# Node stage of a graph layer in 49 steps of 1024 nodes, with the scaled h kept in PSUM

**Profile.** How to read it: one execution, slowest core, us unless ns; L and a number is a source line. 1 busy time by engine, 2 the same in 40 slices (tenths; PEclk the granted TensorE clock), 3 DMA queues, 4 the chain that set the end, 5 groups by cost and what they waited for, 6 DMA issues and landing times.

```text
span 904.7 us, 16114 instructions
## 1 busy us (share of the span) xinstructions
PE 727.8 (80%) x3602; PEld 497.0 (55%) x3602; DVE 753.2 (83%) x1597; ACT 709.1 (78%) x1570; POOL 564.9 (62%) x602
## 2 busy tenths in 40 slices
PE   1477787877788868887887518999999999999996
PEld 1345554554456545554654305666666666666664
DVE  5799999988888998898898814888888888888887
ACT  0587877778767786678677217999999999999997
POOL 7777777777777777777777017655555555555530
PEclk9999889888888888889889658999999999999998
DMA  6234444444444544444443132433333344344431
GB/s 110 51 85 119 110 110 117 96 104 123 96 96 98 123 101 96 99 117 107 96 94 97 48 96 72 118 111 113 107 112 111 108 112 113 108 111 112 109 92 46
DMA packets 157189, 91.44 MB, mean 101 GB/s; under 512 B 71338, under 2 KB 147748, under 8 KB 157156
## 3 DMA queue, kind: packets, MB, share of 16 engines
q1 hardware_dynamic: 131890, 64.54, 25.2%
q0 software_dynamic: 18880, 25.73, 14.4%
q10 hardware_dynamic: 6392, 0.90, 0.6%
HBM read 52.31 MB, written 38.79 MB: 101 GB/s over the span
## 4 chain that ended last, share of the span: by engine, by line
ACT 22%; issue 11%; DVE 7%; PE 5%; POOL 3%; DMA 2%; DVEq 0%; ACTq 0%; SPq 0%; POOLq 0%
ACT below L1098 7%; ACT e_msg L1080 6%; DVE row_out L849 4%; ACT z_sq L1085 4%; POOL x_src L496 3%; ACT o_t L1103 3%; ACT z_log L1108 2%; PE psum L966 2%; DMA seg_rows<-mrg,cut_at 1%; PE psum L914 1%; DVE state L737 1%; PE psum L974 1%; DVE z_var L841 1%; PE psum L916 0%; PE psum L958 0%
## 5 line engine op out<-in xcount | busy, mean ns | idle before, releaser
L496 POOL DMA_INDIRECT x_src<-in_x_dram,src_idx x368 | 348.9, 948 | 112.2 <-issue 108.3
L519 POOL DMA_INDIRECT log_d<-seg_rows,pair_row x196 | 186.8, 953 | 154.2 <-DVE o_sum L825 106.7
L1045 ACT ACTIVATE row_out<-psum,eps_col 128x1024 f32<-128x1024 f32 x49 | 54.6, 1115 | 112.4 <-PE psum L922 112.3
L1064 ACT ACTIVATE off_p<-node_ids,minus_p 128x128 bf16<-128x128 bf16 x392 | 119.0, 386 | 25.3 <-DVE mid_int L614 25.3
L914 PE MATMUL psum<-ident,attr 128*128 128x128 f32 x392 | 104.2, 358 | 21.4 <-DMA x_src<-in_x_dram,src_idx 21.4
L966 PE MATMUL psum<-below,mean_w 128*128 128x512 f32 x196 | 110.1, 644 | 11.0 <-ACT below L1098 4.7
L816 DVE SCALAR_TENSOR_TENSOR e_msg<-psum,b_c,e_exp 128x512 f32<-128x512 f32 x98 | 73.6, 751 | 49.9 <-ACT e_exp L1093 49.7
L958 PE MATMUL psum<-w_t,e_msg 128*128 128x64 f32 x784 | 109.1, 282 | 1.7 <-ACT e_msg L1080 1.7
L974 PEld LDWEIGHTS psum<-o_t,w_t 128*128 128x128 f32 x392 | 74.9, 191 | 52.5 <-issue 46.4
L958 PEld LDWEIGHTS psum<-w_t,e_msg 128*128 128x128 f32 x784 | 95.7, 192 | 13.5 <-ACT e_msg L1080 1.9
L974 PE MATMUL psum<-o_t,w_t 128*128 128x256 f32 x392 | 101.6, 382 | 0.5 <-ACT o_t L1103 0.5
(11 more groups left out here) (173 smaller groups left out, 1469.8 us busy)
## 6 DMA issues: line engine op xcount, KB each, us to landing
seg_rows<-row_out SPq DMA_DIRECT2D x98, 256.0 KB, 2.7
x_src<-in_x_dram SPq DMA_DIRECT2D x97, 128.0 KB, 2.0
out_dram<-row_out SPq DMA_DIRECT2D x97, 128.0 KB, 1.8
attr<-in_edge_attr_dram SPq DMA_DIRECT2D x91, 128.0 KB
x_src<-in_x_dram,src_idx POOLq DMA_INDIRECT x368
log_d<-seg_rows,pair_row POOLq DMA_INDIRECT x196
attr<-in_edge_attr_dram ACTq DMA_DIRECT2D x6, 128.0 KB
x_src<-in_x_dram,src_slot POOLq DMA_INDIRECT x24
```

The lines of the kernel that those rows point to most:

```text
L496: nc.gpsimd.indirect_dma_start(out=x_src[:, slot, k, half, :], out_offset=None, in_=x, in_offset=bass.IndirectOffsetOnAxis(ap=which, axis= ...
L519: nc.gpsimd.indirect_dma_start(out=agg[:, j % 4, 2 * q:2 * q + 2, :].rearrange("p k c -> p (k c)"), out_offset=None, in_=seg_rows[0:NO_ROW ...
L1064: ins = a.activation(off_p[:, 2 * k + half, :], node_ids[:, :], ACT.Abs, bias=minus_p[:, bass.ds(h.j * G + k, 1), half])
```

**Timings so far.**

| what | before |
|---|---|
| time, median of 3 runs | 907.42 us (906.49 to 907.52) |
| the profiled execution's own time | 906.51 us |
| its span in the profile | 904.7 us |
| TensorE matmul busy | 727.8 us, 80% |
| VectorE busy | 753.2 us, 83% |
| ScalarE busy | 709.1 us, 78% |
| GpSimd busy | 564.9 us, 62% |
| first gather of the node stage (L519) | at 540.51 us of the span |

**Computes.**

```python
# x (50000, 64); src, dst (50000,), sorted by dst; edge_attr_64 (50000, 64); all f32 / i32
msg = relu(x[src] + edge_attr) + EPS
m = segment_max(msg, dst)
e = exp(msg - m[dst])
alpha = e / segment_sum(e, dst)[dst]
agg = segment_sum(alpha * msg, dst)          # edge stage ends here
out = agg + x                                # node stage: 50000 nodes
h = out @ W1.T + b1                          # 64 -> 128
h = relu(layer_norm(h) * g1 + be1)           # over the 128 features
y = h @ W2.T + b2                            # 128 -> 64
return layer_norm(x + y)                     # over the 64 features
```

**Modification.** A step of the node stage takes 1024 nodes instead of 512, so there are 49 steps instead of 98; GpSimd makes four gathers per step instead of two. The transposed sum fills a whole PSUM bank, and W1 is multiplied by two products over 64 rows each (rows 0 to 63 and 64 to 127) instead of two over 128 rows of which half were zeros. VectorE writes the scaled h back into its two PSUM banks, ScalarE's relu reads it there and writes SBUF. h has two buffers of two banks instead of four of one, the averaged squares two banks, y one bank instead of two halves. On VectorE the sum of rows for the next step comes first in the order, and the operations of each engine's step are in a new order with fewer steps of depth. The tables that lead from nodes to rows are rebuilt for eight nodes per partition; the node stage's buffers lie in other tiles of the edge stage.

```diff
+K = 8
+NODES = P * K
+PAIRS = K // 2
...
-        w1_t = sb("w1_t", [P, 2, P])
+        w1_t = sb("w1_t", [P, P])
...
-        ot_ps = psum[:, 0, 0:2 * P]
-        h_ps = psum[:, 1:5, :].rearrange("p s (r n) -> p s r n", r=2)
-        var_ps = psum[:, 5, :]
-        y_ps = psum[:, 6:8, 0:G * C]
+        ot_ps = psum[:, 0, :]
+        h_ps = psum[:, 1:5, :].rearrange("p (s h) n -> p s h n", h=2)
+        var_ps = psum[:, 5:7, :]
+        y_ps = psum[:, 7, :]
...
                 wait(pool, o_summed, j - 3)
                 pool.sem_inc(gathers_open, 1)
-                for q in range(2):
+                for q in range(PAIRS):
                     nc.gpsimd.indirect_dma_start(
...
@@ -808,38 +814,36 @@
             v.tensor_scalar(mrg[0:C, 15:16], mrg[0:C, 14:15], mrg[0:C, 12:13], EPS, ALU.mult, ALU.add).then_inc(m_dve, 1)
             def nodes(slot):
-                s = slot.step(-3)
-                if s:
-                    dve.wait_ge(hinv_made, s.j + 1)
-                    wait(dve, y_made, s.j - 1)
-                    v.scalar_tensor_tensor(h_n[:, s.slot % 2].rearrange("p r q n -> p r (q n)"), h_ps[:, s.slot % 4],
-                                           b1_c[:, 0:1], inv[:, s.slot % 2], ALU.add, ALU.mult).then_inc(h_scaled, 1)
-                s = slot.step(0)
-                if s:
-                    dve.wait_ge(agg_here[s.slot], 32 * s.turn + 32)
+                s = slot.step(1)
+                if s:
+                    dve.wait_ge(agg_here[s.slot], 16 * PAIRS * s.turn + 16 * PAIRS)
                     dve.wait_ge(x_here[s.slot], 16 * s.turn + 16)
                     wait(dve, o_turned, s.j - 1)
                     v.tensor_tensor(o_sum[:, s.slot % 2], agg[:, s.slot % 4], x_in[:, s.slot], ALU.add).then_inc(o_summed, 1)
+                s = slot.step(-2)
+                if s:
+                    dve.wait_ge(hinv_made, s.j + 1)
+                    v.scalar_tensor_tensor(h_ps[:, s.slot % 2], h_ps[:, s.slot % 2], b1_c[:, 0:1], inv[:, s.slot % 2],
+                                           ALU.add, ALU.mult).then_inc(h_scaled, 1)
                 s = slot.step(-4)
                 if s:
+                    dve.wait_ge(z_squared, s.j + 1)
+                    wait(dve, zlog_made, s.j - 1)
+                    v.tensor_reduce(z_var[:, s.slot % 2, :], z_sq[:, s.slot % 2], AX_X, ALU.add).then_inc(zvar_made, 1)
+                s = slot.step(-3)
+                if s:
                     dve.wait_ge(y_made, s.j + 1)
-                    v.tensor_tensor(z[:, s.slot % 4], y_ps[:, s.slot % 2].rearrange("p (k c) -> p k c", k=G),
+                    v.tensor_tensor(z[:, s.slot % 4], y_ps.rearrange("p (k c) -> p k c", k=K),
                                     x_in[:, s.slot], ALU.add).then_inc(z_made, 1)
                     dve.wait_ge(z_made, s.j + 1)
                     v.tensor_reduce(z_sum[:, s.slot % 2, :], z[:, s.slot % 4], AX_X, ALU.add).then_inc(z_summed, 1)
                     dve.wait_ge(z_summed, s.j + 1)
                     v.scalar_tensor_tensor(z[:, s.slot % 4], z_sum[:, s.slot % 2, :].rearrange(
-                        "p (k a) -> p k a", a=1).broadcast_to((P, G, C)), -1.0 / C, z[:, s.slot % 4],
+                        "p (k a) -> p k a", a=1).broadcast_to((P, K, C)), -1.0 / C, z[:, s.slot % 4],
                         ALU.mult, ALU.add).then_inc(z_centered, 1)
-                s = slot.step(-5)
-                if s:
-                    dve.wait_ge(z_squared, s.j + 1)
-                    wait(dve, zlog_made, s.j - 1)
-                    v.tensor_reduce(z_var[:, s.slot % 2, :], z_sq[:, s.slot % 2], AX_X, ALU.add).then_inc(zvar_made, 1)
-                s = slot.step(-6)
+                s = slot.step(-4)
                 if s:
                     dve.wait_ge(zinv_made, s.j + 1)
@@ -847,9 +851,9 @@
                     if not t.known or t.j >= 0:
                         dve.wait_ge(out_stored[t.slot], 16 * t.turn + 16)
                     v.tensor_tensor(res[:, s.slot % 4], z[:, s.slot % 4], z_inv[:, s.slot % 2, :].rearrange(
-                        "p (k a) -> p k a", a=1).broadcast_to((P, G, C)), ALU.mult).then_inc(normed, 1)
-            pipeline(dve, nodes, NB, R, 0, 6, back=6 + 4)
+                        "p (k a) -> p k a", a=1).broadcast_to((P, K, C)), ALU.mult).then_inc(normed, 1)
+            pipeline(dve, nodes, NB, R, 1, 4, back=4 + 4)
         @block.tensor
         def _(pe):
@@ -948,42 +952,42 @@
             pe.wait_ge(weighed, NI)
             def nodes(slot):
-                s = slot.step(-4)
-                if s:
-                    wait(pe, z_made, s.j - 1)
-                    t.matmul(y_ps[:, s.slot % 2], ones_b[:, :], b2_part[:, :, :].rearrange("p k c -> p (k c)"),
-                             start=True, stop=False, skip_group_check=True)
-                    pe.wait_ge(h_relu, s.j + 1)
-                    for k in range(G):
-                        ins = t.matmul(y_ps[:, s.slot % 2, k * C:(k + 1) * C], h_n[:, s.slot % 2, k % 2, k // 2, :],
-                                       w2_t[:, :], start=False, stop=(k == G - 1), skip_group_check=True)
-                    ins.then_inc(y_made, 1)
-                s = slot.step(-2)
-                if s:
-                    pe.wait_ge(sq_made, s.j + 1)
-                    wait(pe, hlog_made, s.j)
-                    t.matmul(var_ps, mean_w[:, :], sq[:, s.slot % 2].rearrange("p r n -> p (r n)"),
-                             start=True, stop=True).then_inc(var_made, 1)
-                s = slot.step(-1)
-                if s:
-                    pe.wait_ge(o_copied, s.j + 1)
-                    wait(pe, h_scaled, s.j - 3)
-                    for half in range(2):
-                        ins = t.matmul(h_ps[:, s.slot % 4, half, :], w1_t[:, half, :],
-                                       o_t[:, s.slot % 2].rearrange("p q n -> p (q n)"), start=True, stop=True)
-                    ins.then_inc(h_made, 1)
                 s = slot.step(0)
                 if s:
                     pe.wait_ge(o_summed, s.j + 1)
                     wait(pe, o_copied, s.j)
-                    for q in range(2):
+                    for q in range(PAIRS):
                         ins = t.transpose(ot_ps[:, q * P:(q + 1) * P],
                                           o_sum[:, s.slot % 2, 2 * q:2 * q + 2, :].rearrange("p k c -> p (k c)"), ident[:, :])
                     ins.then_inc(o_turned, 1)
-            pipeline(pe, nodes, NB, R, 0, 6)
+                s = slot.step(-3)
+                if s:
+                    wait(pe, z_made, s.j)
+                    t.matmul(y_ps, ones_b[:, :], b2_part[:, :].rearrange("p (a c) -> p a c", a=1).broadcast_to((3, K, C)),
+                             start=True, stop=False, skip_group_check=True)
+                    pe.wait_ge(h_relu, s.j + 1)
+                    for k in range(K):
+                        ins = t.matmul(y_ps[:, k * C:(k + 1) * C], h_n[:, s.slot % 2, k % 2, k // 2 * P:(k // 2 + 1) * P],
+                                       w2_t[:, :], start=False, stop=(k == K - 1), skip_group_check=True)
+                    ins.then_inc(y_made, 1)
+                s = slot.step(-1)
+                if s:
+                    pe.wait_ge(sq_made, s.j + 1)
+                    wait(pe, hlog_made, s.j)
+                    for half in range(2):
+                        ins = t.matmul(var_ps[:, half, :], mean_w[:, :], sq[:, s.slot % 2, half, :], start=True, stop=True)
+                    ins.then_inc(var_made, 1)
+                s = slot.step(0)
+                if s:
+                    pe.wait_ge(o_copied, s.j + 1)
+                    wait(pe, h_relu, s.j - 1)
+                    for half in range(2):
+                        ins = t.matmul(h_ps[:, s.slot % 2, half, :], w1_t[half * C:half * C + C, :],
+                                       o_t[half * C:half * C + C, s.slot % 2, :], start=True, stop=True)
+                    ins.then_inc(h_made, 1)
+            pipeline(pe, nodes, NB, R, 0, 3)
         @block.scalar
         def _(act):
@@ -1073,35 +1076,27 @@
             pipeline(act, edges, NI, RE, 3, 2)
             def nodes(slot):
-                s = slot.step(-3)
-                if s:
-                    act.wait_ge(h_scaled, s.j + 1)
-                    hv = h_n[:, s.slot % 2].rearrange("p r q n -> p (r q n)")
-                    a.activation(hv, hv, ACT.Relu, bias=vecs[:, 2:3], scale=vecs[:, 1:2]).then_inc(h_relu, 1)
-                s = slot.step(-5)
+                s = slot.step(-1)
+                if s:
+                    act.wait_ge(h_made, s.j + 1)
+                    wait(act, var_made, s.j - 1)
+                    a.activation(sq[:, s.slot % 2], h_ps[:, s.slot % 2], ACT.Square, bias=b1_c[:, 0:1]).then_inc(sq_made, 1)
+                s = slot.step(0)
+                if s:
+                    act.wait_ge(o_turned, s.j + 1)
+                    wait(act, h_made, s.j - 1)
```

(98 more changed lines are left out.)

44 lines of the change are left out of this document (22 added, 22 removed).

**Outcome.** The kernel now needs 5.5% less time.

The changed kernel takes 856.58 us, the median of four runs (852.68 to 860.3), against 906.95 us for the kernel before beside it: a ratio of 0.9447, 95% interval 0.9388 to 0.9506. The profiled execution took 852.99 us with a span of 851.2 us. The four times fall into two pairs, near 853 and near 860 us; only an execution of the shorter pair has a trace, so what parts them stays open.

The account below looks back on a forecast made before the run. TensorE alone was to bound the node stage at 6.6 us per 1024 nodes: 22 us less over 49 steps, 8 us more for filling and draining, so 14 us less, 893 us, between 866 and 912 us.

Parts of the forecast that it names:

- The sum: Node stage: 49 steps of 6.6 us against 98 of 3.52 us, 22 us less; filling and draining 8 us more; 893 us.
- TensorE's need: Node stage: 6.82 us busy per 1024 nodes, less about 0.2 us for one bias product, leaves 6.6 us; TensorE bounds alone.
- ScalarE was to hold the step: Node stage, if the 64-row products overlap: ScalarE's 5.9 us per 1024 nodes is the limit; with some waits near 866 us.
- "a little": ScalarE's narrow activations: a small unsized saving beside about 0.23 us for each of four wide ones; 5.9 instead of 6.9 us.
- The overlap: TensorE's two 64-row products run at once: about 1 us of 2.06 us per 1024 nodes goes; one chance in three.
- The term for filling and draining: Ends of the node-stage pipeline: twice as wide steps cost 8 us more, some sixteen last-block operations each about 0.4 us longer.
- The way to the slower side: Fewer h and y buffers may stop the chain overlapping: 7.3 us steps add 13 us, near 928 us; slower: 0.20.
- TensorE's term: The node-stage step set by TensorE alone at 6.6 us per 1024 nodes: 49 steps are 323 us.

**Why the prediction was wrong.**

I forecast 893 us, between 866 and 912 us, and 856.58 us was measured: the direction was right, the gain more than three times the forecast one. The main cause of the gain is that the step of the node stage fell from 7.04 to 5.67 us per 1024 nodes, because both engines that could hold it lost work together: ScalarE by wider activations, TensorE by two 64-row products that run side by side. With the 128-row products put back in the changed kernel it took 880.11 us; with ScalarE's wide activations cut in two it took 888.03 us; with the 64-row products alone in the kernel before, still in steps of 512, it took 904.80 us beside 905.71 us. Neither half is worth the whole, and the second, alone, gained next to nothing.

Two steps of the prediction failed. The sum rested on TensorE's need, put at 6.6 us per 1024 nodes from its busy time; it is 5.67 us, 0.42 us less because the need was mis-sized and 0.51 us less because the two 64-row products overlap, which the sum left out. And the range ended at 866 us because, even with that overlap, ScalarE was to hold the step with 5.9 us and some waits; it kept up with 5.67 us.

**ScalarE set the pace before, and saved more than I put.** I put its need at about 5.9 us per 1024 nodes: 0.23 us saved by each of four wide activations and "a little" by the narrow ones. Its timeline of one step of 512 before (square L1098, copy L1103, small logarithm and exponential L1108 and L1111, relu L1080, row square L1085, wide logarithm and exponential L1091 and L1093), and of 1024 after (square L1083, copy L1088, row square L1093, relu L1098, the small pair L1103 and L1106, the wide pair L1112 and L1114):

```profile
703.11 0.67 ACT L1098 ACTIVATE below<-psum,b_c 128x512 f32<-128x512 f32 x1
703.67 0.38 ACT L1103 ACTIVATE o_t<-psum 128x256 f32<-128x256 f32 x1
703.94 0.30 ACT L1108 ACTIVATE z_log<-z_var,eps_col 128x4 f32<-128x4 f32 x1
704.27 0.21 ACT L1111 ACTIVATE z_inv<-z_log 128x4 f32<-128x4 f32 x1
704.38 0.80 ACT L1080 ACTIVATE e_msg<-e_msg,vecs 128x512 f32<-128x512 f32 x1
705.08 0.40 ACT L1085 ACTIVATE z_sq<-row_out 128x256 f32<-128x256 f32 x1
705.39 0.67 ACT L1091 ACTIVATE e_exp<-psum,eps_col 128x512 f32<-128x512 f32 x1
706.09 0.63 ACT L1093 ACTIVATE e_exp<-e_exp 128x512 f32<-128x512 f32 x1
706.62 0.67 ACT L1098 ACTIVATE below<-psum,b_c 128x512 f32<-128x512 f32 x1
```

```profile
703.28 1.10 ACT L1083 ACTIVATE state<-psum,b_c 128x1024 f32<-128x1024 f32 x1
704.28 0.59 ACT L1088 ACTIVATE state<-psum 128x512 f32<-128x512 f32 x1
704.75 0.63 ACT L1093 ACTIVATE work<-work 128x512 f32<-128x512 f32 x1
705.27 1.20 ACT L1098 ACTIVATE same_bc<-psum,vecs 128x1024 f32<-128x1024 f32 x1
706.36 0.30 ACT L1103 ACTIVATE z_log<-z_var,eps_col 128x8 f32<-128x8 f32 x1
706.70 0.21 ACT L1106 ACTIVATE z_inv<-z_log 128x8 f32<-128x8 f32 x1
706.84 1.12 ACT L1112 ACTIVATE state<-psum,eps_col 128x1024 f32<-128x1024 f32 x1
707.98 1.06 ACT L1114 ACTIVATE state<-state 128x1024 f32<-128x1024 f32 x1
708.95 1.10 ACT L1083 ACTIVATE state<-psum,b_c 128x1024 f32<-128x1024 f32 x1
```

By distances from start to start, two steps before against one after: square 1.12 to 1.00 us, copy 0.54 to 0.47, row square 0.62 to 0.52, relu 1.40 to 1.09, the small logarithm and exponential 0.88 to 0.48, the wide logarithm 1.40 to 1.14, the wide exponential 1.06 to 0.97: 7.02 to 5.67 us. The four wide ones save 0.78 us where I had put 0.91 us; the narrow ones, "a little" in my sum, save 0.57 us, of which the small logarithm and exponential, on 4 or 8 columns, have 0.40 us: such a pair takes 0.48 instead of 0.44 us for twice the nodes and now comes half as often. With the four wide activations cut in two the step was 6.26 us, so much of the narrow ones' saving stayed. A logarithm whose result the next instruction reads also has a longer distance than a square of the same width (0.70 against 0.56 us at 512 columns), and that too now comes once. That ScalarE set the pace before is read from this timeline, where it never stands still, and from the 64-row products alone, which gained nothing.

**TensorE's need was mis-sized.** I took its busy time, 6.82 us per 1024 nodes, as its work, less 0.2 us for one bias product 6.6 us. Run as the limit, with 128-row products and 1024-node steps, TensorE needs 6.18 us. Part of the difference is waiting that busy time hides: a product is shown as busy to the end of its span, though the next one could start sooner (the two passes of the mean, TensorE's average of the squares, were shown with 1.13 us and the next product started after 0.96 us). TensorE's weight load (PEld) did wait for ScalarE's square before, from 540 to 880 us of the span:

```profile
PEld psum L966 <- ACT below L1098: 20.1, 79, 1.2
```

That is 20.1 us in total, 79 times. From the start of the w2 products to the mean it had 1.17 us per 512 nodes, and 1.84 us per 1024 when TensorE was the limit (701.09 to 702.93 us with 128-row products): 0.5 us of waiting per 1024 nodes, of which only 7.04 - 6.82 = 0.22 us showed as idle; the other 0.28 us I had booked as work. So the need before was about 6.54 us, an estimate from these distances. The rest, 0.36 us, the wider step saves: by distances, two steps before against one with 128-row products, the mean went from 1.92 to 1.77 us, the transposes from 0.64 to 0.53, the bias product from 0.42 to 0.32; I had allowed 0.2 us. The Trainium skill, Perfetto Trace Analysis, at its head, calls matmul busy time a bad metric because matmuls are pipelined; the trace agrees, with 6.82 us busy where some 6.54 us were needed.

**The overlap was given one chance in three, and it came.** The two 64-row products have 1.06 us until the next start, and 1.72 us as 128-row products in the same place. That is 0.66 us where I had allowed 1 us, half of 2.06 us; the 2.06 us were lengths of spans, and by distances the products had 1.72 us before as well. Another 0.16 us are lost around them, in the mean ahead (1.87 for 1.77 us) and the transposes behind (0.59 for 0.53 us), so 0.51 us per step or 25 us in all come off. In the kernel before, with half the columns, the same two places lost 0.15 us, so this loss does not grow with the product: that is why 64-row products over 256 columns gained only 0.08 us there. The Trainium skill, TensorEngine Tiling (Array Packing), Key Properties, says that tiles work independently; the trace agrees, with 1.06 against 1.72 us. The same section of the Trainium skill says that a change of tiling mode drains the engine; the 0.15 and 0.16 us fit that, though no run shows a drain by itself.

**The term for filling and draining was too small.** I estimated 8 us more, from some sixteen operations of the last block, each 0.4 us longer; it was 14 us, 19 to 33 us, of which the part behind ScalarE's last square has 10 us (13.1 to 23.3 us).

**The way to the slower side did not open.** I feared that two buffers of h and one of y would break the overlap of the engines. They did not: all steps but the first three were 5.66 to 5.67 us long, and TensorE showed 200.00 us busy of 200. But the order carries that: with VectorE's sum of rows put back behind the scaling the kernel took 1163.34 us, for the sum then hangs on the exponential of the step before and the transposes on the sum. The scaled h in PSUM, which the title names, has no share that shows: in SBUF again the kernel took 854.44 us. Of the new order and the smaller depth, only the place of the sum was tried by itself.

In numbers, the sum should have read: steps 67 us less, fill and drain 14 us more, 53 us less; I wrote 22 less and 8 more. TensorE's term alone, 49 x (6.6 - 5.67) = 46 us, takes the 893 us to 847 us, and 6 us more for filling and draining to 853 us, near the 852.99 us of the profiled execution.

**What to carry to other kernels.**

Where two engines both look full, one of them may be following the other, as TensorE followed ScalarE here: take each one's need from distances between starts where nothing is waited for, not from its busy time. Widening steps helps the engine with a fixed cost and a wait per instruction, and the smallest instructions most; look at once for what then relieves the next one, since of the 50 us gained here 27 us were left without the 64-row products and 19 us without the wide activations. A contraction over 64 rows padded with zeros to 128 is worth splitting into two row halves, here with outputs in different banks, once TensorE is the limit and the products are wide: at 512 columns 0.51 us of 1.72 us was gained, at 256 columns only 0.08 us of 0.86 us.

**What the runs showed of the hardware.**

- Two f32 products over rows 0 to 63 and 64 to 127, of 512 columns each, took 1.06 us from start to the next instruction, and two over 128 rows 1.72 us; with 256 columns it was 0.63 against 0.86 us. The 128-row instructions just before and behind them took 0.16 us and 0.15 us longer in sum.
- A relu of 128 x 1024 took 1.20 us from PSUM and 1.24 us in place in SBUF, 1.09 and 1.13 us until the next start.
- On ScalarE a logarithm of 128 x 512 whose result the next instruction reads had 0.70 us until that one's start, a square of the same size 0.56 us.
- TensorE's granted clock was 1.00 (2.4 GHz) from 600 to 800 us with the narrow activations, where TensorE waited 0.28 to 0.45 us per step. With the sum of rows late it was 0.68 on average from 560 to 820 us, where TensorE was busy for 197 us of 260; in one turn, after 3.15 us of standing idle, it fell to 0.50 (1.2 GHz), and the mean then took 3.65 us instead of 1.87 us.
